# An adaLN transformer block on 8 cores: interleaved score matmuls, a layer norm in pieces, and a new order of issue

**Profile.** The page is one execution under the profiler, slowest core; times in us unless marked ns, Lnnn a source line. Parts: engine busy times, 40 slices in busy tenths (PEclk is TensorE's granted clock), DMA queues, the critical chain, the costliest instruction groups (busy, mean ns, idle before and its releaser), DMA issues.

```text
span 338.8 us, 4711 instructions; the slowest of 8 cores (336.1 to 338.8 us)
## 1 busy us (share of the span) xinstructions
PE 318.7 (94%) x1684; PEld 266.0 (79%) x1684; DVE 241.5 (71%) x411; ACT 182.4 (54%) x336; POOL 71.3 (21%) x56
## 2 busy tenths in 40 slices
PE   6999899989999978988999999999999999999994
PEld 2778688668769767788988888888888888888882
DVE  2999896499197998476977777777656666666625
ACT  3274547695788596207844455555544455555420
POOL 1000302999677973200000000000000000000003
PEclk9999999979999995599999999999999999999999
DMA  7999999979992578411769788978854656600003
GB/s 181 311 334 317 337 338 313 340 262 284 315 317 80 190 257 237 153 36 62 212 232 268 246 262 238 264 242 267 260 195 147 206 183 195 190 0 2 0 0 124
DMA packets 20191, 71.10 MB, mean 210 GB/s; under 512 B 2628, under 2 KB 2628, under 8 KB 20168
## 3 DMA queue, kind: packets, MB, share of 16 engines
q1 hardware_dynamic: 19730, 70.79, 65.9%
q10 hardware_dynamic: 438, 0.02, 0.1%
HBM read 69.75 MB, written 1.05 MB: 209 GB/s over the span
## 4 chain that ended last, share of the span: by engine, by line
PE 66%; DVE 14%; ACT 6%; issue 4%; POOL 3%; DVEq 3%; DMA 3%; SPq 0%; ACTq 0%; POOLq 0%
PE ps L1364 21%; PE ps L1368 11%; PE ps L1065 9%; PE ps L1066 8%; PE ps L1067 8%; DVE raw L746 5%; POOL aw_l L317 3%; DMA x_other<-x_in 3%; DVEq L800 2%; PE ps L1268 2%; ACT ht_h L458 2%; PE ps L1187 1%; PE ps L1186 1%; DVE ht_l L809 1%; PE ps L1247 1%
## 5 line engine op out<-in xcount | busy, mean ns | idle before, releaser
L752 DVE TENSOR_TENSOR mlp_w<-raw,mlp_w 128x1024 fp32r<-128x1024 f32 x63 | 77.9, 1238 | 14.9 <-ACT mlp_w L421 14.9
L1364 PE MATMUL ps<-h,mlp_w 128*128 128x512 f32 x312 | 77.8, 391 | 0.3 <-ACT gb_row L556 0.3
L421 ACT CAST mlp_w<-raw 128x1024 fp32r<-128x1024 f32 x65 | 68.0, 1048 | 0.0
L1364 PEld LDWEIGHTS ps<-h,mlp_w 128*128 128x128 f32 x312 | 57.2, 188 | 11.8 <-ACT gb_row L556 0.7
L1368 PEld LDWEIGHTS ps<-h,mlp_w 128*128 128x128 f32 x312 | 42.6, 190 | 3.1
L399 POOL TENSOR_TENSOR y_sb<-y_sb,x_own 128x512 f32<-128x512 f32 x2 | 2.6, 1277 | 195.5 <-DVE y_sb L1055 195.5
L1368 PE MATMUL ps<-h,mlp_w 128*128 128x256 f32 x312 | 43.5, 282 | 0.0
L746 DVE SCALAR_TENSOR_TENSOR raw<-raw,s_row 128x1024 f32<-128x1024 f32 x28 | 39.6, 1437 | 0.0
L668 ACT COPY g_part<-ps 128x256 f32<-128x256 f32 x21 | 7.8, 372 | 50.4 <-PE ps L1368 49.1
L1065 PE MATMUL ps<-mlp_w,a_h 128*128 128x512 f32 x84 | 33.1, 394 | 0.0
L1066 PE MATMUL ps<-mlp_w,a_h 128*128 128x512 f32 x84 | 32.9, 392 | 0.0
(11 more groups left out here) (172 smaller groups left out, 614.4 us busy)
## 6 DMA issues: line engine op xcount, KB each, us to landing
raw<-w_mlp SPq DMA_DIRECT2D x65, 512.0 KB, 4.8
raw<-w_mod SPq DMA_DIRECT2D x48, 512.0 KB, 9.1
raw<-w_qk SPq DMA_DIRECT2D x8, 512.0 KB, 13.5
raw<-w_v SPq DMA_DIRECT2D x4, 512.0 KB, 12.5
raw<-w_o SPq DMA_DIRECT2D x4, 512.0 KB, 10.2
x_other<-x_in SPq DMA_DIRECT2D x2, 512.0 KB, 6.6
x_own<-x_in SPq DMA_DIRECT2D x2, 512.0 KB, 7.4
y_out<-y_sb SPq DMA_DIRECT2D x4, 256.0 KB, 2.1
```

Of the source, the lines that this page charges most:

```text
L421: COPY(split_of(n)[0], slot(("w", n))).then_inc(w_hi, 1)
L752: V.tensor_tensor(lo, slot(("w", n)), hi.bitcast(F32), ALU.subtract).then_inc(lo_dve, 1)
L1364: mm(ps[:, bank, :], wh[:, c], h2[:, k].rearrange("p s a t -> p (s a t)"), start=k == 0, stop=False)
```

**Old kernel.**

| | before |
|---|---|
| time, median of 3 runs | 341.44 us (341.25 to 342.47) |
| profiled execution, its own time | 340.83 us |
| its span, slowest core (of 336.1 to 338.8) | 338.8 us |
| TensorE matmul busy | 318.7 us (94%) |
| VectorE busy | 241.5 us (71%) |
| ScalarE busy | 182.4 us (54%) |
| GpSimd busy | 71.3 us (21%) |
| moved by DMA | 71.10 MB, 210 GB/s |

**Reference program.**

```python
mod = (silu(c) @ wmod).reshape(4, 6, 1, -1)
sa, ca, ga, sb, cb, gb = (mod[:, i] for i in range(6))
ga, gb = sign(ga) * maximum(abs(ga), 0.25), sign(gb) * maximum(abs(gb), 0.25)
h = layernorm(x) * (1 + ca) + sa
x = x + ga * attention(h)      # 8 heads of 64; masked positions get -10000; output bias b_o
h = layernorm(x) * (1 + cb) + sb
x = x + gb * ffn(h)            # (silu(h @ Wg.T) * (h @ Wu.T)) @ Wd.T, D_FF 2752
```

**Patch.**

- `scores(u)` issues the matmuls of units u and u + 1 in turn (an even head, whose q and k lie on partitions 0 to 63, then an odd one on 64 to 127; banks u % 2 and (u + 1) % 2), and is called six times instead of twelve.
- The second layer norm is cut into calls. ScalarE normalises columns 512 to 1023, VectorE the others. For s = 1 the inverse root is ScalarE's square root, a reciprocal and one Newton step instead of three steps from an integer guess.
- The masks are made on ScalarE as int16 from a ReLU of the difference of positions; before, VectorE compared into uint8.
- The low part of the output bias moves from GpSimd to VectorE, and its DMA to the start.
- The order of the calls changes on all engines. The last two products by `gb_row` on VectorE stay in PSUM.

The diff, cut to its core (what is left out is mostly order, and the semaphores' names):

```diff
...
-        mask = sb("mask", [P, 3, EARLY], U8)
+        mask = sb("mask", [P, 3, EARLY], mybir.dt.int16)
 
...
-            output_bias_lo()
             weight_lo(8)
             weight_lo(9)
             weight_lo(10)
+            weight_lo(11)
+            pool.wait_ge(s_ready, 1)
             multiply_mod(0)
-            pool.wait_ge(s_ready, 1)
-            weight_lo(11)
             multiply_mod(1)
             multiply_mod(2)
+            tail_diagonal(0)
             multiply_mod(3)
...
+            for r in (0, 32):
+                act.dma_start(ga_row[BO + r:BO + r + 1, :], b_o).then_inc(bo_loaded, 16)
             act.dma_start(bqk[:], b_qk).then_inc(small_loaded, 16)
...
+            COPY(bo_r[BO:P, :], bo_rows).then_inc(bo_hi, 1)
             act.wait_ge(s_full, 1)
             A(s_row[:], ps[:, 0:2, :].rearrange("p b c -> p (b c)"), ACT.Silu).then_inc(s_ready, 1)
             act.wait_ge(consts, 2)
             A(rt[:, 0:1], eps_col[:], ACT.Sqrt)
+            act.wait_ge(qpos_loaded, 16)
+            A(tail_e[:, 0, :], qpos[:], ACT.Copy, scale=-1.0).then_inc(query_negated, 1)
+            act.wait_ge(kpos_full, 1)
+            act.wait_ge(query_negated, 1)
+            for n, b in enumerate((0, 0, 1)):
+                A(mask[:, n, :], ps[:, 2, EARLY * b:EARLY * b + EARLY], ACT.Relu, bias=tail_e[:, 0, b:b + 1]
+                  ).then_inc(masks_ready, 1)
...
-                    act.wait_ge(bo_zeroed, 1)
-                    for r in (0, 32):
-                        act.dma_start(ga_row[BO + r:BO + r + 1, :], b_o).then_inc(bo_loaded, 16)
-                if k == 3:
-                    act.wait_ge(bo_loaded, 32)
-                    COPY(bo_r[BO:P, :], bo_rows).then_inc(bo_hi, 1)
...
+            def normalise_half(s):
+
+                act.wait_ge(norm_shift, s + 1)
+                A(xn2[:, s, 512:], x_own[:, s, 512:], ACT.Identity, bias=rt[:, s:s + 1], scale=rs[:, 1, s:s + 1]
+                  ).then_inc(xn2_by_act, 1)
+
+            def root_table():
+
+                A(ve[:, 3:4], eps_col[:], ACT.Sqrt)
+
+            def variance_root():
+
+                act.wait_ge(mv_ready, 2)
+                A(ve[:, 1:2], mv[:, 1:2, 1], ACT.Sqrt, bias=eps_col[:]).then_inc(root_ready, 1)
 
...
             normalise_values(5)
-            probs_hi(8)
             probs_hi(9)
+            exponents(10)
             weight_hi(16)
             normalise_values(6)
-            exponents(10)
+            sum_mod(8)
             weight_hi(17)
+            exponents(11)
+            normalise_values(7)
+            weight_hi(18)
             sum_mod(9)
-            normalise_values(7)
-            exponents(11)
+            probs_hi(10)
             sum_mod(10)
-            weight_hi(18)
+            probs_hi(11)
             normalise_values(8)
-            probs_hi(10)
+            normalise_half(0)
             sum_mod(11)
             scale_ready()
-            normalise_values(9)
-            probs_hi(11)
             mlp_input_hi(0, 0)
...
+            def norm_stats(t):
+
+                V.drain()
+                V.bn_aggr(mv[:, t, :], stats[:, t])
+                V.drain()
+                c = slice(t, t + 1)
                 V.tensor_scalar(ve[:, c], mv[:, c, 1], EPS, None, ALU.add)
                 V.tensor_scalar(hv[:, c], mv[:, c, 1], EPS, -0.5, ALU.add, ALU.mult)
                 V.drain()
                 V.tensor_scalar(rs[:, 0, c].bitcast(I32), ve[:, c].bitcast(I32), -0.5, 1597463007.0, ALU.mult, ALU.add)
-                V.drain()
-                for it in range(3):
-
-                    y, y2 = rs[:, it % 2, c], rs[:, (it + 1) % 2, c]
-                    V.tensor_scalar(rt[:, c], y, y, hv[:, c], ALU.mult, ALU.mult)
-                    V.drain()
-                    V.tensor_scalar(y2, rt[:, c], 1.5, y, ALU.add, ALU.mult)
-                    V.drain()
+
+            def norm_step(t, it):
+
+                c = slice(t, t + 1)
+                y, y2 = rs[:, it % 2, c], rs[:, (it + 1) % 2, c]
+                V.drain()
+                V.tensor_scalar(rt[:, c], y, y, hv[:, c], ALU.mult, ALU.mult)
+                V.drain()
+                V.tensor_scalar(y2, rt[:, c], 1.5, y, ALU.add, ALU.mult)
+
+            def norm_by_root(t):
+
+                c = slice(t, t + 1)
+                V.drain()
+                V.bn_aggr(mv[:, t, :], stats[:, t]).then_inc(mv_ready, 1)
+                V.drain()
+                V.tensor_scalar(hv[:, c], mv[:, c, 1], EPS, -0.5, ALU.add, ALU.mult)
+                dve.wait_ge(root_ready, 2)
+                V.reciprocal(rs[:, 0, c], ve[:, c])
+                norm_step(t, 0)
 
             def input_stats():
...
                 V.bn_stats(stats[:, s, dh, :], x_own[:, s, 512 * dh:512 * dh + 512])
 
             def normalise(s):
-                layer_stats(s, 1)
-                for kh in range(2):
-                    c = slice(512 * kh, 512 * kh + 512)
-                    V.tensor_scalar(xn2[:, s, c], x_own[:, s, c], mv[:, s, 0:1], rs[:, 1, s:s + 1], ALU.subtract,
-                                    ALU.mult).then_inc(xn2_ready, 1)
+                c = slice(s, s + 1)
+                V.drain()
+                V.scalar_tensor_tensor(out=rt[:, c], in0=mv[:, c, 0], scalar=-1.0, in1=rs[:, 1, c], op0=ALU.mult,
+                                       op1=ALU.mult).then_inc(norm_shift, 1)
+                V.tensor_scalar(xn2[:, s, 0:512], x_own[:, s, 0:512], mv[:, s, 0:1], rs[:, 1, c], ALU.subtract,
...
             mask_scores(0)
+            mask_scores(1)
+            key_lo(2)
+            key_lo(3)
             row_max(0)
+            row_max(1)
+            value_lo(0)
...
+            modulate(25)
+            transposed_values_lo(0)
+            probs_lo(8)
+            mask_scores(10)
+            probs_lo(9)
+            mask_scores(11)
+            denominators(8)
+            row_max(10)
+            residual_scale(0, 0)
             modulate(26)
-            mask_scores(10)
-            transposed_values_lo(0)
-            denominators(6)
-            denominators(7)
-            probs_lo(7)
-            denominators(8)
-            mask_scores(11)
-            modulate(27)
-            row_max(10)
-            probs_lo(8)
-            residual_scale(0, 0)
-            probs_lo(9)
+            residual_add(0, 0)
             row_max(11)
-            denominators(9)
-            residual_add(0, 0)
             residual_scale(0, 1)
-            denominators(10)
             residual_add(0, 1)
             residual_stats(0, 0)
             residual_stats(0, 1)
+            norm_stats(0)
+            denominators(9)
+            norm_step(0, 0)
+            denominators(10)
+            norm_step(0, 1)
+            norm_step(0, 2)
             normalise(0)
-            denominators(11)
+            modulate(27)
...
             def scores(u):
-                s, heads = UNITS[u]
-                if u < 2:
-                    pe.wait_ge(q_lo, 2 * u + 2)
-                else:
-                    pe.wait_ge(exp_done, u - 1)
-                pe.wait_ge(k_lo, heads[-1] // 2 + 1)
-                n = S // len(heads)
-                for i, h in enumerate(heads):
-                    p, rows, c = h // 2, slice(HD * (h % 2), HD * (h % 2) + HD), slice(P * s, P * s + P)
-                    last = three(ps[:, u % 2, n * i:n * i + n], q_h[rows, p, c], q_l[rows, p, c], k_h[rows, p, 0:n],
-                                 k_l[rows, p, 0:n], True, True)
-                last.then_inc(sc_full, 1)
+
+                s, n = UNITS[u][0], S // len(UNITS[u][1])
+                heads = [h for v in (u, u + 1) for h in UNITS[v][1]]
+                pe.wait_ge(q_lo, PAIRS)
+                pe.wait_ge(k_lo, max(heads) // 2 + 1)
+                if u:
+                    pe.wait_ge(exp_done, u)
+                c = slice(P * s, P * s + P)
+                for i in range(len(UNITS[u][1])):
+                    for part in range(3):
+                        for v in (u, u + 1):
+                            h = UNITS[v][1][i]
+                            p, rows = h // 2, slice(HD * (h % 2), HD * (h % 2) + HD)
+                            q, k = ((q_h, k_h), (q_h, k_l), (q_l, k_h))[part]
+                            last = mm(ps[:, v % 2, n * i:n * i + n], q[rows, p, c], k[rows, p, 0:n],
+                                      start=part == 0, stop=part == 2)
+                            if i == len(UNITS[u][1]) - 1 and part == 2:
+                                last.then_inc(sc_full, 1)
...
-                pe.wait_ge(xn2_ready, 2 * s + kh + 1)
+                pe.wait_ge(xn2_by_act if kh else xn2_ready, s + 1)
...
@@ -1276,54 +1324,48 @@
             values(0, 1)
             values(0, 2)
             scores(0)
-            scores(1)
             values(0, 3)
-            probs_transpose(0)
             values(1, 0)
-            scores(2)
-            scores(3)
             values(1, 1)
             values(1, 2)
             values(1, 3)
...
-            output_bias(0, 0)
```

(172 more changed lines are left out.)

67 lines of the change are left out of this document (31 added, 36 removed).

**Forecast.** The prediction took TensorE, busy 94% of the span, to bound the kernel. Scores 3, first tile's norm 2, second tile's 0.5, clock 2.5 and masks, bias and V tile 0.5 sum to 8.5 of 341.4: 333.0 us, range 327.5 to 339.5.

**Outcome.** Change in run time: -0.97%.

Nine executions of the changed kernel took 337.52 to 345.99 us, median 343.72; before, run beside them, had a median of 341.7 us. The ratio to before is 0.9903, 95% interval 0.9874 to 0.9931, so about 338 us against the 341.44 of the table. A ratio here counts only executions in which neither die (cores 0 to 3, cores 4 to 7) is over 1% longer than the other at a lower clock, and that lie within 1.5% of the kernel's fastest; for the changed kernel that leaves two of the nine. Of the six executions in which no core's clock was under 0.93, three took 337.52 to 339.26 us and three 345.66 to 345.99, with a median of 342.5, which is no gain over before.

The account below looks back on a forecast made before the run.

Parts of the forecast that it names:

- the clock's term: After TensorE's idle time before the second norm's transposes: shorter idle saves a third of about 8 us half-clock loss, 2.5 us.
- The prediction's way to a slower kernel: Scores calls: both banks needed, five softmax waits of 1 us, no overlap, 2 us half-clock stretches; 344 us; slower 0.07.
- Interleaved scores: Scores matmuls on disjoint partition halves run at once, halving 8 us of issue; 4 us or nothing, taken as 3 us.
- First tile's norm: Second norm's chain: 3.39 us modulation product moves behind normalisation, half of 1.57 us normalising goes to ScalarE; 2 us.
- Masks, bias and the V tile: Mask making, output bias and the earlier low part of the fourth V tile: together 0.5 us.
- the second tile's norm: Second norm, second tile: two Newton steps of about 0.65 us and a block product ahead of transposes go; 0.5 us.

**Why the prediction was wrong, and where it was right.**

Forecast were 333.0 us (327.5 to 339.5), a gain of 2.5%. Measured were a ratio of 0.9903, about 338 us, and a median over all nine executions of 343.72 us, against 341.7 us for the kernel before, run beside them. In the ratio the direction held and the size did not; over all executions nothing was gained.

**Main cause of the measured outcome.** The change makes an undisturbed core 8.1 us faster (median span 329.1 us against 337.2), but it also makes TensorE stand still twice near 90 us, 1 to 2 us each, and on one to five of the eight cores of every execution TensorE then falls to 1.2 GHz and stays there long, nearly always busy. In the profiled execution three cores ran 13.7, 17.1 and 20.5 us at half clock there and ended at 334.7, 337.2 and 337.5 us; an undisturbed core, core 0, ended at 328.9. In the executions near 346 us the longest core took 344 us. The kernel is as slow as its slowest core.

The waits arise as follows. TensorE is done with the V products 6.9 to 8.5 us earlier by core, but the first output-projection weight lands from HBM 1.3 to 4.3 us later than before (at 88.7 us before and 90.0 us after on core 0, at 88.1 and 91.9 us on core 5). ScalarE's list has the cast of that weight ahead of the exponentials for the next scores, and the paired call needs one unit's exponentials more than the single call did. The value sum now follows the V products more closely too, and waits for the low part of the last V tile.

That the clock costs the time, and not the waits themselves, was shown by adding work. With 14 idle matmuls added in those two waits and nothing else changed, no core fell there, and the kernel took 333.5 and 333.8 us, 0.9776 of before. With the wait for the exponentials made longer (2.0 to 3.9 us instead of 1.0 to 2.1), all eight cores fell, and it took 347 to 349 us, 1.0192 of before. The Trainium skill, page "TensorE: Matmul & The Clock Gate", section "What's actually happening", says "the default state is throttled, and activity releases the throttle". The added matmuls agree with it; but on core 5 TensorE was busy without a gap from 96 to 108 us and the clock stayed at 0.50, so here activity did not release it for 12 us, and the measurement decides.

**The step that failed** is the clock's term. The prediction counted a gain of 2.5 us, for a third of the loss in the 18 us at half clock after TensorE's wait for the second norm, as a shorter wait might prevent or shorten that stretch. There were two errors in it. First, the wait did not become shorter but grew from 3.7 to 4.3 us, and the stretch stayed: all eight cores ran 13.7 us at half clock there, where before six ran 10.2 us, one 13.7, and only the slowest core, from which the 18 us had been read, more, 17.0. Time at half clock is also cheap there. With 18 more idle matmuls in that wait about 9 us of it went, and the time from there to the end fell by 1.5 us; TensorE then waited 1.3 us for GpSimd's sum of the head values. Second, a new stretch at half clock appeared near 92 us, in a place where TensorE ends last (VectorE's chain to the second norm stood 1.14 us for TensorE's output product at its start), and cost 5.8 to 8.6 us on the three cores that had it in the profiled execution. The prediction's way to a slower kernel named new waits of 1 us for the softmax and new half-clock stretches of 2 us; the waits were of that size, the clock three to four times as dear.

That an undisturbed core gained 8.1 us, close to the 8.5 us of the sum, is luck: the clock's term gave nothing, and the others came out as follows.

**Interleaved scores, 3 us expected.** That a pair runs at once was right. The trace after has two score matmuls in each slot of 0.11 us (256 columns), and one such pair in each 0.23 us at 512 columns, so 12 narrow and 12 wide pairs save 4 us of TensorE's issue time. The same page of the Trainium skill (section "Why this matters for your kernels") says that small-K matmuls in distinct row groups run concurrently, and the trace agrees. How much of the 4 us reaches the end is not shown. A run that issued each call's even heads first and then its odd heads left all wide pairs and half of the narrow ones running at once; it lost 0.7 us of issue time, and its undisturbed cores took 332.6 us against 331.5.

**First tile's norm, 2 us expected: nothing.** The last V product starts 8.4 us earlier than before on core 0 (87.45 against 95.84 us), the transposes of the second norm 8.7 us earlier (120.85 against 129.58), so this stage gave 0.3 us there; on the other four undisturbed cores it gave 0.3 us at most, and on one of them it took 0.75 us longer. The 3.39 us modulation product went behind the normalisation as foreseen, but it had stood ahead of VectorE's first product with the gate row, and another, of 1.22 us, that had stood ahead of it was put in behind that first product. From VectorE's first product with the gate row to the first transpose it took 9.0 us before (119.56 to 128.6, core 3) and 9.6 us after (111.26 to 120.85, core 0). ScalarE's half of the normalisation and the shorter list were paid back by the product between.

**Masks, bias and the V tile, 0.5 us expected: 0.8 to 3.3 us by core.** This was under-read. Before, GpSimd subtracted the output bias's low part while VectorE multiplied a modulation product. The two rows of before, core 0, from GpSimd and VectorE:

```profile
37.40 2.96 POOL L310 TENSOR_TENSOR bo_r<-ga_row,bo_r 32x1024 fp32r<-32x1024 f32 x1 [34.78 <-ACT bo_r L467]
```

```profile
36.90 1.22 DVE L746 SCALAR_TENSOR_TENSOR raw<-raw,s_row 128x1024 f32<-128x1024 f32 x1
...
38.04 3.41 DVE L746 SCALAR_TENSOR_TENSOR raw<-raw,s_row 128x1024 f32<-128x1024 f32 x1
```

The product takes 1.22 us alone; the second started while GpSimd was at work, and ended 1.1 us after GpSimd did (40.36 us), so it took 3.41 us. TensorE then stood still for 2.12 us, on every core, and on three of the eight (0, 4 and 6) it ran 3.4 us at half clock from 44 us on or a little later. With the subtraction on VectorE at the start, the product at the same place takes 1.22 us:

```profile
38.02 1.22 DVE L774 SCALAR_TENSOR_TENSOR raw<-raw,s_row 128x1024 f32<-128x1024 f32 x1
```

and the Q and K products end 2.7 us earlier on core 0 (last one started at 60.31 against 63.01 us). On the three cores that had fallen they end 2.3 to 3.3 us earlier, on the other five 0.8 to 2.1. The Trainium skill, page "SBUF — State Buffer", section "Summary: rules for kernel authors", says that a VectorE operation with two SBUF inputs and a GpSimd one reading SBUF block each other, the later one fully; the trace agrees. No run undid this edit alone, so its size is read from the traces; the masks' move to ScalarE is in it, and how the gain is shared is not shown.

The rest of the 8.4 us on core 0, and most of the gain on every core, came between the Q and K products and the end of V, 5.7 us on core 0 (27.1 us against 32.8): 1 us of shorter waits, 2 us of pairing by the issue times (12 narrow and 3 wide pairs), and a stretch of 3.4 us at half clock from 71 to 75 us that is gone; the remaining microsecond was not traced. Six of the eight cores had that stretch before. From the first transposes to the end of the span the new kernel takes 207.1 us at the median of the cores and before took 207.8, so that part, in which the second tile's norm was expected to give 0.5 us, gave 0.7, and nothing on core 0; what gave it is not shown.

**What to carry to other kernels.**

When a change brings the bounding engine forward, read the next stage for what it will then wait for, and ask of every stretch at half clock which engine ends last in it: 17 to 20 us of it cost 8.3 to 8.6 us on cores where TensorE was bound, and 9 us less of it gave 1.5 us where others ended last. Waits of 1 to 2 us can cost several times their length if the clock falls after them, and then the slowest of eight cores decides. Look at the clock of every core, not only at the mean. In a list with fixed order, an operation that waits for HBM holds up all behind it; but moving it is no sure remedy. With the weight's cast behind the exponentials, that wait went, two others of 0.8 and 0.7 us came, and the ratio was 0.9999 instead of 0.9903. And read from the trace that an edit did what it was made for: the one that was to undo the pairs left most of them.

**What the runs showed of the hardware.**

- The same program at the same place falls to half clock on some cores and not on others, with nearly equal waits (0.96 and 2.14 us: stayed; 0.96 and 2.12 us: fell).
- The fall can follow a single wait of 2.12 us (before, at 44 us, on three of eight cores that all had this wait), and two waits with 1.2 us of matmuls and some transposes between them. The stretch after 91 us lasted 14 to 20 us in the changed kernel's profiled execution, the one after 120 us 14 us; with the longer wait it was 17 to 27 us. TensorE was busy in nearly all of it.
- Matmuls whose result nobody reads held the clock: 14 of them on eight cores, and the mean clock stayed at 0.970 to 0.979 on each.
- Two matmuls on partitions 0 to 63 and 64 to 127 run at once even when they are not issued in turn: with three wide ones of one half issued ahead of three of the other, the first of each started together (83.06 us), and the six took the time of three.
- A VectorE product of 1.22 us with two SBUF inputs took 3.41 us beside a GpSimd subtraction on 32 partitions, and ended 1.1 us after it.
